# Fourteen of 32 feed-forward chunks by seven block products, and three small loads issued later

## The edit

The chunks 3, 5, ..., 29 of each half are computed as a 2x2 block product (w1 or w2, by even or odd contraction tiles, by the two token tiles) with seven products of four matmuls instead of eight. The weights' layout in memory follows. VectorE forms sums and differences of x1 once for each half (`x1_forms`) and of the weights for each such chunk (`up_sums`), combines the seven products (`up_combine`) and gates in two pieces; ScalarE copies three products out of PSUM and applies silu in two pieces. A seven-product chunk takes seven of the eight banks and a plain one four; `wait_up_bank` waits for the last reader of each bank. The buffer of silu results is one instead of two. At the start the transfers of identity, mask and scales are issued behind ScalarE's eight casts of Wk instead of ahead of them.

```diff
+UP7 = tuple(range(3, 30, 2))
+UP_BASE = [0]
+for _c in range(31):
+    UP_BASE.append(UP_BASE[-1] + (8 if _c in UP7 else 4))
...
-        self.s1t = [at(f"s1t{i}", TMP_O + 6 * KB1 - (8 - 4 * i) * KB1, [128, 1024], F32) for i in range(2)]
+        self.utmp = [at(f"utmp{i}", SUM_O + (8 + 2 * i) * KB1, [128, 512], F32) for i in range(4)]
+        self.s1t = at("s1t", SUM_O + 12 * KB1, [128, 1024], F32)
+        self.xadd = at("xadd", B_O + 16 * KB1, [128, 3, 4, 512], BF16)
+        self.xsub = at("xsub", B_O + 28 * KB1, [128, 4, 512], BF16)
...
+    def up_products(self, e, t, c):
...
+        e.wait_ge(s["usum"], 2 * seven_before(32 * t + c) + 2)
+        e.wait_ge(s["xform"], 8 * (t + 1))
+        for j in range(7):
+            self.wait_up_bank(e, t, c, j)
...
+            for k in range(4):
...
+                i = e.matmul(self.up_bank(c, j), wf[:, wi, k, :], x, start=(k == 0), stop=(k == 3))
+            i.then_inc(s["up_mm"], 1)
...
+    def up_sums(self, e, t, c):
...
+        e.tensor_add(out=self.wadd[0][:], in0=raw[:, 0:3], in1=raw[:, 1:4]).then_inc(s["usum"], 1)
+        e.tensor_sub(out=self.wsub[0][:], in0=raw[:, 0:2], in1=raw[:, 2:4]).then_inc(s["usum"], 1)
...
+    def x1_forms(self, e, t):
...
+        e.tensor_add(out=self.xadd[:, 0], in0=x12, in1=x11).then_inc(s["xform"], 1)
+        e.tensor_add(out=self.xadd[:, 1], in0=x11, in1=x22).then_inc(s["xform"], 1)
+        e.tensor_add(out=self.xadd[:, 2], in0=x22, in1=x21).then_inc(s["xform"], 1)
+        e.tensor_sub(out=self.xsub[:], in0=x12, in1=x22).then_inc(s["xform"], 1)
+        for k in range(4):
...
+            e.tensor_sub(out=self.xsub2[k], in0=x11[:, k], in1=x21[:, k]).then_inc(s["xform"], 1)
...
+    def up_combine(self, e, t, c):
...
+        e.wait_ge(s["ucopied"], 3 * f + 2)
+        e.wait_ge(s["gate"], gates(g))
+        e.tensor_add(out=tc[:], in0=tb[:], in1=ta[:]).then_inc(s["ucomb"], 1)
+        self.wait_up(e, g, M3)
+        e.wait_ge(s["ucomb"], 8 * f + 1)
+        e.tensor_add(out=ta[:], in0=self.up_bank(c, M3), in1=ta[:]).then_inc(s["ucomb"], 1)
...
+        e.wait_ge(s["ucomb"], 8 * f + 7)
+        e.tensor_add(out=td[:], in0=td[:], in1=self.up_bank(c, M6)).then_inc(s["ucomb"], 1)
+        s2 = self.scl[:, 1, c:c + 1]
+        e.wait_ge(s["silu"], gates(g) + 2)
+        e.scalar_tensor_tensor(out=self.hid[:, 2 * (c % 2) + 1, c // 2, :], in0=tb[:], scalar=s2, in1=tc[:],
+                               op0=Alu.mult, op1=Alu.mult).then_inc(s["gate"], 1)
+        e.wait_ge(s["ucomb"], 8 * f + 8)
+        e.scalar_tensor_tensor(out=self.hid[:, 2 * (c % 2), c // 2, :], in0=td[:], scalar=s2, in1=ta[:],
+                               op0=Alu.mult, op1=Alu.mult).then_inc(s["gate"], 1)
...
+                if c == 0:
+                    self.x1_forms(e, t)
+                    self.up_sums(e, t, min(UP7))
+                if c in UP7 and c + 2 in UP7:
+                    self.up_sums(e, t, c + 2)
...
         self.load_table(e, TAB_LNEXP)
+        for o in range(8):
+            e.wait_ge(s[f"first{o}"], 32)
+            e.copy(out=self.wkb[:, o, 512:1024], in_=self.wkf[o][:, 512:1024]).then_inc(s["first_a"], 1)
         e.dma_start(out=self.idf[:], in_=self.d_id).then_inc(s["small"], 16)
         e.dma_start(out=self.dm[:], in_=self.d_dm).then_inc(s["small"], 16)
         e.dma_start(out=self.scl[:], in_=self.d_scl).then_inc(s["small"], 16)
-        for o in range(8):
-            e.wait_ge(s[f"first{o}"], 32)
-            e.copy(out=self.wkb[:, o, 512:1024], in_=self.wkf[o][:, 512:1024]).then_inc(s["first_a"], 1)
...
+        self.wait_up(e, g, M5)
+        e.copy(out=ta[:], in_=self.up_bank(c, M5)).then_inc(s["ucopied"], 1)
+        self.wait_up(e, g, M4)
+        e.copy(out=tb[:], in_=self.up_bank(c, M4)).then_inc(s["ucopied"], 1)
+        e.wait_ge(s["ucomb"], 8 * f + 2)
+        e.activation(out=ta[:], in_=ta[:], func=Act.Silu, scale=s1).then_inc(s["silu"], 1)
+        e.copy(out=td[:], in_=self.up_bank(c, M3)).then_inc(s["ucopied"], 1)
+        e.wait_ge(s["ucomb"], 8 * f + 5)
+        e.activation(out=tc[:], in_=tc[:], func=Act.Silu, scale=s1).then_inc(s["silu"], 1)
```

More of the change, by code:

```diff
@@ L104, in piece_count, with seven_before, up_count, gates @@
     return 4 * sum(products(x) for x in range(r)) + (q + 1) * products(r)
+UP7 = tuple(range(3, 30, 2))
+def seven_before(g):
+    t, c = divmod(g, 32)
+    return t * len(UP7) + sum(1 for x in UP7 if x < c)
+def up_count(g):
+    return 2 * g + 5 * seven_before(g)
+def gates(g):
+    return g + seven_before(g)
+UP_BASE = [0]
+for _c in range(31):
+    UP_BASE.append(UP_BASE[-1] + (8 if _c in UP7 else 4))
+UP_BEFORE = {}
+_last = {}
+for _c in range(32):
+    for _j in range(7 if _c in UP7 else 4):
+        UP_BEFORE[_c, _j] = _last.get((UP_BASE[_c] + _j) % 8)
+    for _j in range(7 if _c in UP7 else 4):
+        _last[(UP_BASE[_c] + _j) % 8] = (_c, _j)
 SUB_AT = [max(2 * i + 1, 10 + i) if i < 15 else 31 for i in range(16)]
@@ L139, in __init__ @@
         self.d_wv = din("wv", [4, 128, 2, 1024])
-        self.d_up = din("wblk", [32, 128, 2, 8, 128])
+        self.d_up = din("wblk", [32, 128, 4, 4, 128])
         self.d_h = (din("h1t", [16, 4, 128, 4, 4, 128]), din("h2t", [16, 4, 128, 4, 4, 128]))
@@ L202, in __init__ @@
         self.tmp = [at(f"tmp{i}", TMP_O + 2 * i * KB1, [128, 512], F32) for i in range(3)]
-        self.s1t = [at(f"s1t{i}", TMP_O + 6 * KB1 - (8 - 4 * i) * KB1, [128, 1024], F32) for i in range(2)]
+        self.utmp = [at(f"utmp{i}", SUM_O + (8 + 2 * i) * KB1, [128, 512], F32) for i in range(4)]
+        self.s1t = at("s1t", SUM_O + 12 * KB1, [128, 1024], F32)
+        self.xadd = at("xadd", B_O + 16 * KB1, [128, 3, 4, 512], BF16)
+        self.xsub = at("xsub", B_O + 28 * KB1, [128, 4, 512], BF16)
+        self.xsub2 = [self.fadd[:, 0, 15, :], self.fadd[:, 1, 15, :], self.fadd[:, 2, 15, :], self.fsub[:, 0, 15, :]]
         self.s3 = at("s3", SUM_O, [128, 1024], F32)
@@ L209, in __init__ @@
             "xq_ld0 xq_ld1 f_t f_pt f_mm f_y f_bn f_mv f_lnv f_rstd f_nb f_x1 xt_mm xt_ev rows_st late x1_ld "
-            "up_mm silu gate fadd0 fsub0 fadd1 fsub1 wsum h_mm copied comb gelu dn_mm z_mul z_add z_bn z_mv z_lnv z_rstd z_nb z_last z_out store").split()
+            "up_mm ucopied ucomb usum xform silu gate fadd0 fsub0 fadd1 fsub1 wsum h_mm copied comb gelu dn_mm z_mul z_add z_bn z_mv z_lnv z_rstd z_nb z_last z_out store").split()
         self.s = {n: nc.alloc_semaphore(name=n) for n in names}
@@ L231, in piece @@
         if k == "up":
-            return self.d_up[x[2]].rearrange("p w a f -> p (w a f)")
+            return self.d_up[x[2]].rearrange("p b k f -> p (b k f)")
         if k == "h":
@@ L249, in wait_weight_used @@
         if x[0] == "up":
-            e.wait_ge(s["up_mm"], 2 * (32 * x[1] + x[2] + 1))
+            e.wait_ge(s["up_mm"], up_count(32 * x[1] + x[2] + 1))
         elif x[0] == "h":
@@ L332, in first_differences @@
         s = self.s
-        e.wait_ge(s["gate"], 32 * t + 2 * i + 2)
+        e.wait_ge(s["gate"], gates(32 * t + 2 * i + 2))
         if t == 0:
@@ L495, in tensor_program @@
                     e.wait_ge(s["z_mul"], 16)
[L496 to L506, removed]
+                self.up_products(e, t, c)
             for g in range(2):
@@ L537, in last_products, with up_bank, wait_up_bank @@
         return x
+    def up_bank(self, c, j):
+        b = (UP_BASE[c] + j) % 8
+        return self.ps[:, b * 512:(b + 1) * 512]
+    def wait_up_bank(self, e, t, c, j):
+        s = self.s
+        before = UP_BEFORE[c, j]
+        if before is None:
+            return
+        x, i = before
+        g = 32 * t + x
+        f = seven_before(g)
+        if x not in UP7:
+            e.wait_ge(s["silu" if i < 2 else "gate"], gates(g) + 1)
+            return
+        if i in (M5, M4, M3):
+            e.wait_ge(s["ucopied"], 3 * f + i + 1)
+        if i in (M3, M2, M1, M7, M6):
+            e.wait_ge(s["ucomb"], 8 * f + {M3: 2, M2: 6, M1: 7, M7: 5, M6: 8}[i])
+    def up_products(self, e, t, c):
+        s = self.s
+        raw = self.weights(("up", t, c)).rearrange("p (b k f) -> p b k f", b=4, k=4)
+        if c not in UP7:
+            for w in range(2):
+                for dd in range(8):
+                    for th in range(2):
+                        if dd == 0:
+                            self.wait_up_bank(e, t, c, 2 * w + th)
+                        i = e.matmul(self.up_bank(c, 2 * w + th), raw[:, (2, 0)[w] + dd % 2, dd // 2, :],
+                                     self.x1fm[:, dd, th * 512:(th + 1) * 512], start=(dd == 0), stop=(dd == 7))
+                i.then_inc(s["up_mm"], 1)
+            return
+        e.wait_ge(s["usum"], 2 * seven_before(32 * t + c) + 2)
+        e.wait_ge(s["xform"], 8 * (t + 1))
+        for j in range(7):
+            self.wait_up_bank(e, t, c, j)
+            wk, wi = W_FORM[j]
+            wf = {"raw": raw, "add": self.wadd[0], "sub": self.wsub[0]}[wk]
+            ak, ai = A_FORM[j]
+            for k in range(4):
```

(97 more changed lines are left out.)

## What the kernel has to compute

```python
def _tlin(x, w, s):
    return jnp.einsum('bsi,oi->bso', x, w) * s
h = jax.nn.silu(_tlin(x, w1_w, w1_s)) * _tlin(x, w2_w, w2_s)     # 1024 -> 4096, the stage changed
h = jax.nn.gelu(_tlin(h, h1_w, h1_s), approximate=False)         # 4096 -> 4096
h = jax.nn.gelu(_tlin(h, h2_w, h2_s), approximate=False)         # 4096 -> 4096
return _tlin(h, w3_w, w3_s)                                      # 4096 -> 1024
```

## Baseline

| what | value |
|---|---|
| time, median of 3 | 2883.85 us (2883.3 to 3391.56) |
| the profiled execution's own time | 2882.11 us |
| its span, slowest core (8 cores: 2873.0 to 2880.5) | 2880.5 us |
| TensorE busy | 2847.4 us, 99% |
| VectorE busy | 1221.7 us, 42% |
| ScalarE busy | 631.1 us, 22% |
| granted TensorE clock, every core | 0.998 or 0.999 |
| TensorE's share of the chain that ended last | 97%; matmuls of the first feed-forward stage (L504) 15% |
| 652 to 873 us (first feed-forward stage, first half) | TensorE busy 220.69 of 221, VectorE 66.53, ScalarE 41.21 |
| 1761 to 1982 us (the same, second half) | TensorE busy 221.00 of 221, VectorE 68.19, ScalarE 41.34 |

### Profiler output for the unedited kernel

The page is one execution under the profiler, slowest core; times in us unless marked ns, Lnnn a source line. Parts: engine busy times, 40 slices in busy tenths (PEclk is TensorE's granted clock), DMA queues, the critical chain, the costliest instruction groups (busy, mean ns, idle before and its releaser), DMA issues.

```text
span 2880.5 us, 37197 instructions; the slowest of 8 cores (2873.0 to 2880.5 us)
## 1 busy us (share of the span) xinstructions
PE 2847.4 (99%) x13712; PEld 1311.1 (46%) x13712; DVE 1221.7 (42%) x1795; ACT 631.1 (22%) x943; POOL 226.2 (8%) x432
## 2 busy tenths in 40 slices
PE   7999999999999999999999999999999999999998
PEld 3444444454444444444444444444444444444443
DVE  2333334462334444464444423233444464444414
ACT  2333333362111111111111202111111111111101
POOL 1000000100000000000000010000000000000000
PEclk9999999999999999999999999999999999999999
DMA  9330234764444555545555576444555554555554
GB/s 193 59 59 10 50 59 79 120 184 87 74 80 83 87 88 88 88 82 87 88 88 88 98 132 134 77 75 82 87 88 88 88 88 82 88 87 88 88 117 110
DMA packets 82271, 260.63 MB, mean 90 GB/s; under 512 B 18224, under 2 KB 18608, under 8 KB 81840
## 3 DMA queue, kind: packets, MB, share of 16 engines
q0 software_dynamic: 61632, 223.37, 46.2%
q1 hardware_dynamic: 17728, 26.23, 2.9%
q10 hardware_dynamic: 2736, 8.65, 0.9%
HBM read 466.88 MB, written 12.58 MB: 166 GB/s over the span
## 4 chain that ended last, share of the span: by engine, by line
PE 97%; DMA 2%; DVE 0%; issue 0%; ACT 0%; SPq 0%; DVEq 0%; POOLq 0%; ACTq 0%
PE ps L594 52%; PE ps L504 15%; PE ps L399 8%; PE ps L371 8%; PE ps L535 7%; PE ps L475 2%; PE ps L605 2%; PE pst L384 1%; DMA wb<-w3t 1%; PE ps L447 1%; DMA wkf<-wk 1%; PE ps L437 1%; PE pst L420 0%; PE pst L410 0%; PE ps L374 0%
## 5 line engine op out<-in xcount | busy, mean ns | idle before, releaser
L646 DVE TENSOR_TENSOR wadd<-wb 128x1536 bf16<-128x1536 bf16 x248 | 237.3, 957 | 701.6 <-PE ps L594 666.5
L594 PE MATMUL ps<-hid,wadd 128*128 128x512 bf16 x1984 | 509.1, 379 | 0.0
L594 PE MATMUL ps<-fadd,wsub 128*128 128x512 bf16 x1984 | 468.7, 379 | 0.0
L594 PE MATMUL ps<-fsub,wb 128*128 128x512 bf16 x1984 | 468.7, 379 | 0.0
L504 PE MATMUL ps<-x1fm,wb 128*128 128x512 bf16 x2048 | 442.3, 379 | 1.6 <-DVE y L755 1.6
L504 PEld LDWEIGHTS ps<-x1fm,wb 128*128 128x128 bf16 x2048 | 200.3, 98 | 243.5 <-issue 2.1
L594 PEld LDWEIGHTS ps<-fadd,wsub 128*128 128x128 bf16 x1984 | 194.1, 98 | 234.1
L594 PEld LDWEIGHTS ps<-hid,wadd 128*128 128x128 bf16 x1984 | 194.1, 98 | 234.1
L594 PEld LDWEIGHTS ps<-fsub,wb 128*128 128x128 bf16 x1984 | 194.1, 98 | 234.1
L971 ACT COPY tmp<-ps 128x512 f32<-128x512 f32 x62 | 36.3, 586 | 1007.3 <-PE ps L594 1007.3
L594 PE MATMUL ps<-fadd,wadd 128*128 128x512 bf16 x992 | 254.6, 379 | 0.0
(11 more groups left out here) (87 smaller groups left out, 1841.3 us busy)
## 6 DMA issues: line engine op xcount, KB each, us to landing
wb<-h1t POOLq DMA_DIRECT2D x128, 512.0 KB, 5.1
wb<-h2t POOLq DMA_DIRECT2D x128, 512.0 KB, 5.1
wb<-wblk POOLq DMA_DIRECT2D x64, 512.0 KB, 5.1
rxt<-xkt POOLq DMA_DIRECT2D x32, 512.0 KB, 12.9
rxk<-xk POOLq DMA_DIRECT2D x32, 512.0 KB, 12.4
wb<-w3t POOLq DMA_DIRECT2D x24, 512.0 KB, 5.4
xqt<-xqtok ACTq DMA_DIRECT2D x16, 512.0 KB, 3.5
out<-z SPq DMA_DIRECT2D x16, 512.0 KB, 2.7
```

The source lines that it names most:

```text
L594: x = e.matmul(ps[:, (n % 8) * 512:(n % 8 + 1) * 512], wf[:, wi, k, :], af[:, ai, 4 * q + k, :], start=(q == 0 and k == 0), stop=(q == 3 a ...
L646: e.tensor_add(out=self.wadd[hp % 2][:], in0=raw[:, 0:3], in1=raw[:, 1:4]).then_inc(s["wsum"], 1)
```

## Forecast, written ahead of the run

The prediction took the first feed-forward stage to be bound by TensorE alone. From 2883.85 us it took 24.2 for matmuls, added 1 for stalls and took 1 for the start: 2859.7 us, stated as 2860, range 2852 to 2870 us.

## On the chip

Faster: a run takes 0.95% less time than it did.

The changed kernel took 2855.66 us (median of 4 runs, 2855.53 to 2857.81). The ratio to the kernel before is 0.9905, with a 95% interval of 0.9881 to 0.9929: 27.4 us less of 2883.6, faster, and by less than 2%. The profiled execution took 2855.6 us, with spans of 2847.6 to 2854.1 us and a granted clock of 0.999 on every core.

The account below looks back on a forecast made before the run.

Parts of the forecast that it names:

- 112 x 0.216 = 24.2 us on the path that sets the end: First feed-forward stage: 28 seven-product chunks leave out 112 TensorE matmuls of 0.216 us each, saving 24.2 us.
- VectorE just keeps up: First feed-forward stage: VectorE's work for a pair of chunks takes about 12.6 us against TensorE's 12.96 us.
- The banks it frees are wanted 1.4 us later or more: First feed-forward stage: TensorE needs the banks that VectorE frees only 1.4 us later or more.
- I take 1 us for small stalls: An allowance of 1 us added to the forecast time for small stalls.
- I estimate 1 us less: Kernel start: with three small transfers out of the loads' way, TensorE's 16.7 us wait for the casts shrinks by 1 us.
- The strongest other way: Semaphore hops make VectorE's pair 14.5 us; TensorE waits 1.5 us in 28 pairs, 42 us lost against 25 gained: 2901 us.

## Afterwards

### Why the prediction came out as it did

The prediction named 2860 us with a range of 2852 to 2870; the time was 2855.66, inside, and 4 us below. The main cause of the outcome is the one it named: 112 matmuls fewer on an engine that never idles in this stage. The stage went from 221.0 to 208.9 us in each half, 24.2 us in all, and with 64 instead of 112 matmuls left out it took 214.1 us, as the pace of 0.216 us says. Of the 27.4 us by the ratio (interval 20.5 to 34.3), the traces place 26.3: the last matmul starts at 2841.2 us on average over the cores where it started at 2867.5. Point by point:

- "112 x 0.216 = 24.2 us on the path that sets the end": right, 24.2 measured. The Trainium skill, in "TensorE: Matmul & The Clock Gate" (Step-by-step: what each phase is for, at "Phases on the wall clock"), gives a back-to-back gap of about 216 ns for matmuls of 512 columns. The trace agrees with 0.216 us.
- "VectorE just keeps up", about 12.6 us for a pair of chunks against TensorE's 12.96: right. VectorE is idle 0.35 us ahead of the plain gate in a pair of 12.95 us, and with 0.6 or 1.8 us of VectorE work added to each pair the pair took 13.11 or 14.31 us, which puts the chain at 12.5 us. The combination's eight steps took 5.7 us as in the later stage, 0.69 us each. The Trainium skill's "VectorE: DVE Perf Modes" (the section on the TRN2 errata) gives (N + 151)/0.96 ns for an fp32 tensor_tensor operation, 691 ns for 512 elements. The rows agree with 0.69 us. The starts, 0.6 to 0.8 us apart by dependence, had to be read from the old stage's timeline, as the prediction did, to get the pair right.
- "The banks it frees are wanted 1.4 us later or more": right, 2.3 us or more in the trace. But the tightest release is one that the prediction does not name, the weight sums, which end 1.55 us before the products that need them. It is these that TensorE waits for as soon as VectorE is given more work.
- "I take 1 us for small stalls": mis-sized. There was none in the stage on any core. The only new wait, up to 0.8 us for a weight sum in a later stage on three of eight cores, is 0.2 us on average, and outside the opening and the changed stage the kernel took as long as before, to 0.1 us on average over the cores.
- "I estimate 1 us less" for the start: mis-sized. In the changed kernel's trace the second half of the kernel's opening stage (x times Wk) began 2.0 us earlier (eight-core means, 46.1 to 44.1 us). With the three small transfers issued late and nothing else changed it was 1.7 us (44.4); put back ahead of the casts in the changed kernel, it was 46.1 again. Over the five kernels measured with late transfers the gain is 1.5 us on average, from 0.8 to 2.0, so part of the 2.0 us of the changed kernel may be chance. The transfers are 0.26 MB beside 6.3 MB of loads, 4%, but they were issued at 1.1 to 2.4 us, among the first loads, and TensorE's longest wait of all (12.8 us on the slowest core before the change) is for just the first of these loads. The Trainium skill's "DMA: Bandwidth & Descriptors" (its paragraph on arbitration) says that a DMA engine takes turns between queues packet by packet. That the first loads were delayed fits it, but no run here looked at the packets.
- These two small terms, and not the mechanism, are the step that failed: plus 1 us for stalls was nothing, and minus 1 us for the start was minus 1.5 to 2. Together they make 2 us of the 4 by which the forecast missed. The other 2 us lie between the two times (2883.85 and 2855.66, 28.2 us apart) and what the traces place (26.3). No run explains them; single executions of the kernel before differ by up to 5 us (2881.8 to 2887.0).
- The strongest other way, VectorE's pair at 14.5 us and a kernel at 2901 us: it did not happen, but it was the right risk. With 1.8 us of extra VectorE work in each seven-product chunk the pair took 14.31 us and the kernel was as slow as before the change (ratio 1.0003). That cost 26 us in the stage and not the 42 that the prediction worked out from 28 waits of 1.5 us. In each half the first three groups of products came on time out of the reserve, the next three lost 0.3 to 1.1 us, and only the last eight lost the full 1.36 us.

What stays open: the 2 us between times and traces, and whether the earlier start shortens the whole kernel. With the three transfers issued late and nothing else changed, the ratio to the kernel before was 0.9994, with an interval (0.9982 to 1.0005) that reaches zero. With them put back early in the changed kernel it took 2858.5 us, 2.8 us more than the changed one.

### What to carry to other kernels

Where one engine has no idle time in a stage, work taken from it came back at its full price here, at two sizes (64 and 112 matmuls), as long as the helper's chain for one period was shorter than the period. Add up that chain by start distances and with the waits for third engines in it, not by durations or by busy time over the length of the stretch. Here VectorE was 85% busy and had 0.35 us left of 12.95. With 0.6 us more per period it fell 0.16 us behind in each of the later ones and just reached the end of the half on its 1.55 us of reserve; 1.8 us more cost the whole gain, with VectorE 89% busy. A reserve hides such a debt only for as many periods as the stage has. And transfers that nobody needs yet are better kept from among the first loads of a kernel: 0.26 MB of them held the start up by 1.5 us on average.

### What the runs showed of the hardware that was not expected

VectorE operations of one shape that wait for the one just before start further apart than independent ones. In the combination, a step that waits for the one before starts 0.8 us behind it (764.22 and 765.01 in the changed kernel's timeline), an independent one 0.6 us (765.01 and 765.62), with the same duration of 0.69 or 0.68. So the profile's durations overlap, and their sum overstates a chain of independent steps and understates a dependent one.

The start of the opening stage differs by 3 us and more between cores (first cast at 9.3 to 12.9 us before). In all seven traces one core of each pair 0 and 1, 2 and 3, 4 and 5, 6 and 7 is later than the other, by 1.1 to 3.6 us at the first cast: cores 0, 3, 5 and 7 before, 1, 2, 4 and 6 with the late transfers alone. Which ones is not a property of the kernel, since it changes between executions of one: the changed kernel's longest spans are on cores 0, 3, 5 and 7 in one execution and on 0, 3, 4 and 6 in the next. A start effect of 2 us can only be seen in the mean over the cores, and even that mean differs by 1.2 us between kernels with the same start.
